# Values two units behind the scores, and the turns of shifts and values moved

## What was changed

`values(q)` is issued two units behind `scores(q)` instead of one, with three buffers of poth instead of two; flat has three instead of four. The turned values go to a bank named in TURN_BANK, which is bank 7 only for groups 0, 1 and 7, so that for the others the next values wait only for the copy out of bank 7. `turn_shift` is issued between the wide products (whose maxima VectorE takes) and the distance products of the next unit, instead of ahead of both. The cross projection is issued among the first 20 units. On GpSimd the cut of the gate weights and the bias of the cross values are moved ahead of the loop, the mask's steps up by some units. Tile 0's steps in the loop come a little earlier, and after the loop its cross values and output come before the last turn of values.

```diff
 UNITS = 2 * B * G
-FLAT = 4
+FLAT = 3
+
+LAG = 2
+POTH = LAG + 1
 AHEAD = 20
...
+
+TURN_BANK = (7, 7, 2, 2, 2, 2, 0, 7)
 
...
         mt = sb("mt", [2 * H, 3, 2, NP, B], BF16)
-        cpat = sb("cpat", [P, S // 2])
         x2T = sb("x2T", [P, 2, TOK], F32R)
...
             xT_sb = sb("xT_sb", [P, B, S], stack=life)
+            cpat = sb("cpat", [P, S // 2], stack=life)
             q32 = sb("q32", [P, 2, B, P], stack=life)
...
             vw = sb("vw", [P, V_RUN + 32 - VC], stack=life)
-            poth = sb("poth", [P, 2, K4, P], stack=life)
+            poth = sb("poth", [P, POTH, K4, P], stack=life)
             table = sb("table", [P, T_WIDE], BF16, stack=life)
...
 
+            def turn_shift(n):
+                pe.wait_ge(negm_done, n + 1)
+                turn(ps[0:2 * H, 2, 0:P], negm[:, n].rearrange("p e h -> p (e h)"), ident).then_inc(negm_turned, 1)
+
...
                 if g == 0 and u >= G:
+                    turn_shift(u // G - 1)
                     pe.wait_ge(negm_copied, u // G)
...
-
-            def turn_shift(n):
-                pe.wait_ge(negm_done, n + 1)
-                turn(ps[0:2 * H, 2, 0:P], negm[:, n].rearrange("p e h -> p (e h)"), ident).then_inc(negm_turned, 1)
 
...
                 if g == 0 and q >= G:
-                    pe.wait_ge(pv_kept, q // G)
+                    pe.wait_ge(pv_kept if TURN_BANK[q // G - 1] == 7 else pv_copied, q // G)
                 for side in range(2):
...
                         at = ((variant * B + b) * H + h) * VC
-                        p = R[f][:, h * B + b, :] if side == 0 else poth[:, q % 2, k, :]
+                        p = R[f][:, h * B + b, :] if side == 0 else poth[:, q % POTH, k, :]
                         last = mm(ps[32 * k:32 * k + 32, 7, g * P:(g + 1) * P], vw[:, at:at + 32], p,
...
                 pe.wait_ge(pv_copied, n + 1)
+                if n == 2:
+                    pe.wait_ge(dist_read, UNITS)
+                    pe.wait_ge(negm_copied, 2 * B)
+                elif TURN_BANK[n] == 2:
+                    pe.wait_ge(pv_kept, n)
+                elif TURN_BANK[n] == 0:
+                    pe.wait_ge(qT_copied, 1)
                 for g in range(G):
-                    last = mm(ps[:, 7, g * K4 * VC:(g + 1) * K4 * VC], pvc[:, g * P:(g + 1) * P],
+                    last = mm(ps[:, TURN_BANK[n], g * K4 * VC:(g + 1) * K4 * VC], pvc[:, g * P:(g + 1) * P],
                               con[:, SEL:SEL + K4 * VC], start=True, stop=True)
...
                 pe.wait_ge(qT_copied, f + 1)
+                if f == 0:
+                    pe.wait_ge(pv_kept, TURN_BANK.index(0))
                 for b in range(B):
...
-
+                if f == 0 and n == 0:
+                    pe.wait_ge(pv_kept, TURN_BANK.index(0) + 1)
                 for b in range(2 * n, 2 * n + 2):
...
             for u in range(AHEAD):
-                if u % G == 0 and u >= G:
-                    turn_shift(u // G - 1)
                 natural(u)
...
                     relative(REL_FIRST + u)
-            cross_projection()
+                elif REL_FIRST + u == 2 * REL_GROUPS:
+                    cross_projection()
             for q in range(UNITS):
                 scores(q)
-                if q % G == 0 and q + AHEAD <= UNITS:
-                    turn_shift((q + AHEAD) // G - 1)
-                if q >= G and q % G == 1:
+                if q + AHEAD == UNITS:
+                    turn_shift(2 * B - 1)
+                if q == 23:
+                    attention_out(0)
+                if q == 25:
+                    turn_x(0, 0)
+                if q == 26:
+                    cross_q(0)
+                if q >= G + LAG and q % G == LAG:
                     turn_values(q // G - 1)
...
                     natural(q + AHEAD)
-                if q == 23:
-                    turn_heads(0)
-                if q == 24:
-                    attention_out(0)
-                if q == 27:
-                    turn_x(0, 0)
-                if q >= 1:
-                    values(q - 1)
+                if q >= LAG:
+                    values(q - LAG)
                 if q in PE_RV:
                     relative_values(0, PE_RV.index(q))
-                if q == 27:
-                    cross_q(0)
-                if q == 28:
+                if q == 22:
+                    turn_heads(0)
+                if q == 26:
                     cross_scores(0)
-                if q == 31:
+                if q == 30:
                     turn_probabilities(0, 0)
+            turn_probabilities(0, 1)
+            values(UNITS - 2)
+            cross_values(0)
             values(UNITS - 1)
-            turn_probabilities(0, 1)
+            cross_out(0)
             turn_values(2 * B - 1)
-            cross_values(0)
             relative_values(1, 1)
-            cross_out(0)
             relative_values(1, 0)
...
                 act.wait_ge(other_added, q + 1)
-                if q >= 2:
-                    act.wait_ge(pv_done, q - 1)
-                    act.wait_ge(border_kept, q - 1)
-                run(poth[:, q % 2].rearrange("p k i -> p (k i)"), ps[:, bank_of("unit", q) + 1, :], ACT.Exp,
+                if q >= POTH:
+                    act.wait_ge(pv_done, q - POTH + 1)
+                    act.wait_ge(border_kept, q - POTH + 1)
+                run(poth[:, q % POTH].rearrange("p k i -> p (k i)"), ps[:, bank_of("unit", q) + 1, :], ACT.Exp,
                     scale=float(DK) ** -0.5).then_inc(exp_other, 1)
...
                 act.wait_ge(pv_done, G * (n + 1))
+                if n >= 1:
+                    act.wait_ge(pv_turned, n)
                 run(pvc[:], ps[:, 7, :], ACT.Copy).then_inc(pv_copied, 1)
...
                     copy_shift((n + 1 - REL_FIRST) // G - 1)
+                if n == 14:
+                    copy_gate_weights()
             copy_cross_values()
...
                     copy_shift((q + AHEAD) // G - 1)
+                if q == 26:
+                    copy_q(0)
                 probabilities(q)
-                if q >= G and q % G == 0:
+                if q >= G and q % G == LAG - 1:
                     copy_values(q // G - 1)
-                if q == 13:
-                    copy_gate_weights()
                 if q in PE_RV:
...
                     copy_heads(0)
-                if q == 26:
+                if q == 25:
                     copy_x(0, 0)
-                if q == 27:
-                    copy_q(0)
+                if q == 28:
+                    cross_exp(0, 0)
                 if q == 29:
-                    cross_exp(0, 0)
+                    cross_exp(0, 1)
                 if q == 30:
-                    cross_exp(0, 1)
-            copy_probabilities(0, 0)
+                    copy_probabilities(0, 0)
+            copy_probabilities(0, 1)
+            copy_context(0)
             copy_values(2 * B - 1)
-            copy_probabilities(0, 1)
             copy_hidden_weights(0, 0)
             copy_hidden_weights(0, 1)
-            copy_context(0)
             copy_relative_values(1, 1)
...
                 gp.tensor_copy(border_tile(f, b, g),
-                               poth[:, q % 2].rearrange("p k (e i) -> p k e i", e=2)[:, :, :, k:k + NX]
+                               poth[:, q % POTH].rearrange("p k (e i) -> p k e i", e=2)[:, :, :, k:k + NX]
                                ).then_inc(border_kept, 1)
...
                 cut_shift(n)
-            for q in range(3):
+                if n == 2:
+                    lower_gate_weights(0)
+                    lower_gate_weights(1)
+            for q in range(FLAT):
                 flatten(q)
+            bias_values()
             for q in range(UNITS):
...
                     centre_slide()
-                if q == 13:
-                    bias_values()
-                if 14 <= q < 16:
-                    lower_gate_weights(q - 14)
-                if q == 22:
+                if q == 20:
                     first_residual(0)
-                if q == 24:
+                if q == 23:
                     reciprocal_deviation(0, 0, 0)
-                if q == 25:
                     reciprocal_deviation(0, 0, 1)
-                if q == 26:
-                    first_residual(1)
+                if q in (21, 22):
+                    turn_mask(0, q - 21)
+                if q in (24, 25):
+                    turn_mask(0, q - 22)
                 if q == 27:
                     second_residual(0)
-                if 25 <= q < 29:
-                    turn_mask(0, q - 25)
-
+            first_residual(1)
             reciprocal_deviation(1, 0, 0)
...
                 v.tensor_copy(pvs[:, n // B, n % B * H:(n % B + 1) * H, :],
-                              ps[:, 7, 0:H * VC].rearrange("p (h c) -> p h c", c=VC)).then_inc(pv_kept, 1)
+                              ps[:, TURN_BANK[n], 0:H * VC].rearrange("p (h c) -> p h c", c=VC)).then_inc(pv_kept, 1)
 
...
                 if p == 0 and layer == 1:
```

(26 more changed lines are left out.)

## The computation

```python
Q = (x @ Wq.T).reshape(B, S, H, dk); K = (x @ Wk.T).reshape(B, S, H, dk); V = (x @ Wv.T).reshape(B, S, H, dk)
rel_idx = jnp.clip(pos[None, :] - pos[:, None], -MAX_REL, MAX_REL) + MAX_REL      # MAX_REL = 32
scores = (jnp.einsum('bihd,bjhd->bhij', Q, K) + jnp.einsum('bihd,ijd->bhij', Q, rel_k_emb[rel_idx])) * inv_sqrt_dk
attn = jax.nn.softmax(scores, axis=-1)
ctx = jnp.einsum('bhij,bjhd->bihd', attn, V) + jnp.einsum('bhij,ijd->bihd', attn, rel_v_emb[rel_idx])
x = _layernorm(x + ctx.reshape(B, S, D) @ Wo.T + b_o)
x = _layernorm(x + cross_attention(x, ctx_1024, ctx_1024, mask))                # one head of 128
h = gelu(tlin(gelu(tlin(silu(tlin(x, w1)) * tlin(x, w2), h1)), h2))             # hidden width 512
x = _layernorm(x + tlin(h, w3))
```

## Baseline

| | before |
|---|---|
| median of 3 runs, us | 257.64 |
| profiled execution, us | 257.65 |
| span of its trace, us | 255.8 |
| TensorE matmuls (PE) busy | 203.7 us, 80% |
| VectorE (DVE) busy | 163.4 us, 64% |
| ScalarE (ACT) busy | 126.3 us, 49% |
| GpSimd (POOL) busy | 88.5 us, 35% |
| chain that ended last | PE 42%, DVE 31%, ACT 9%, POOL 6%, DMA 5%, issue 4% |

### Its profile

The page is one execution under the profiler, slowest core; times in us unless marked ns, Lnnn a source line. Parts: engine busy times, 40 slices in busy tenths (PEclk is TensorE's granted clock), DMA queues, the critical chain, the costliest instruction groups (busy, mean ns, idle before and its releaser), DMA issues.

```text
span 255.8 us, 4788 instructions
## 1 busy us (share of the span) xinstructions
PE 203.7 (80%) x1906; PEld 150.2 (59%) x1906; DVE 163.4 (64%) x353; ACT 126.3 (49%) x197; POOL 88.5 (35%) x149
## 2 busy tenths in 40 slices
PE   1962977776979778995989599766799999789990
PEld 0442745545647656754766375544577888468790
DVE  6994888887999993439795446868344152532605
ACT  2431656563555546737557572444569324555220
POOL 7540022221764628816579302511600020000303
PEclk9995699999999996899799889799599999999999
DMA  5789678301000001013230400200000000000101
GB/s 155 218 228 229 178 199 271 100 3 31 0 5 3 0 3 26 7 25 143 49 120 0 161 8 1 82 0 3 0 0 0 0 4 0 0 0 3 41 1 41
DMA packets 13774, 14.95 MB, mean 58 GB/s; under 512 B 1592, under 2 KB 10936, under 8 KB 13368
## 3 DMA queue, kind: packets, MB, share of 16 engines
q1 hardware_dynamic: 13560, 13.86, 18.5%
q10 hardware_dynamic: 192, 0.79, 1.3%
HBM read 12.34 MB, written 2.29 MB: 57 GB/s over the span
## 4 chain that ended last, share of the span: by engine, by line
PE 42%; DVE 31%; ACT 9%; POOL 6%; DMA 5%; issue 4%; SPq 2%; POOLq 0%; DVEq 0%
PE ps L668 14%; DVE mq L1203 11%; PE ps L524 4%; PE ps L560 4%; PE ps L653 4%; DVE mr L1206 3%; PE ps L531 3%; DVE q_st L1157 3%; DMA q_st<-q_way 2%; PE ps L505 2%; DVE R L1226 2%; POOL silu L1085 2%; PE ps L621 1%; PE ps L679 1%; PE ps L465 1%
## 5 line engine op out<-in xcount | busy, mean ns | idle before, releaser
L668 PE MATMUL ps<-hid,h_upper 128*128 128x512 f32 x128 | 43.0, 418 | 3.3 <-DVE hid L1348 1.6
L1203 DVE TENSOR_REDUCE mq<-ps 128x2 f32<-128x512 f32 x64 | 41.0, 681 | 7.0 <-PE ps L481 6.9
L1065 POOL TENSOR_SCALAR rstd<-mv 128x2 f32<-128x2 f32 x12 | 3.7, 305 | 84.2 <-DVE mv L1296 84.0
L668 PEld LDWEIGHTS ps<-hid,h_upper 128*128 128x128 f32 x128 | 24.3, 197 | 11.1 <-DVE hid L1348 3.0
L836 ACT ACTIVATE poth<-ps 128x512 f32<-128x512 f32 x32 | 19.0, 592 | 22.7 <-DVE ps L1223 22.7
L481 PE MATMUL ps<-k_st,q_st 128*128 128x256 bf16 x128 | 23.9, 288 | 3.8 <-DVE mq L1203 3.7
L668 PE MATMUL ps<-hid,h_lower 128*128 128x512 f32 x64 | 25.7, 402 | 0.0
L821 ACT ACTIVATE R<-ps 128x1024 f32<-128x1024 f32 x16 | 16.3, 1025 | 17.7 <-PE ps L465 17.7
L1050 POOL COPY flat<-q_st 128x512 bf16<-128x512 bf16 x32 | 21.4, 675 | 6.3 <-DMA q_st<-m_way 6.3
L505 PE MATMUL ps<-flat,k_st 128*128 128x128 bf16 x256 | 21.5, 232 | 1.3 <-POOL flat L1050 1.3
L1226 DVE TENSOR_TENSOR R<-ps,R 128x512 f32<-128x512 f32 x32 | 21.9, 683 | 0.3
(11 more groups left out here) (146 smaller groups left out, 421.4 us busy)
## 6 DMA issues: line engine op xcount, KB each, us to landing
k_st<-k_way SPq DMA_DIRECT2D x18, 128.0 KB, 3.1
h_whole<-in_h SPq DMA_DIRECT2D x2, 1024.0 KB, 5.1
q_st<-q_way SPq DMA_DIRECT2D x12, 128.0 KB, 3.4
q_way<-q_part SPq DMA_DIRECT2D x4, 192.0 KB, 3.7
k_way<-k_part SPq DMA_DIRECT2D x4, 192.0 KB, 3.9
k_st<-k_way ACTq DMA_DIRECT2D x6, 128.0 KB, 4.7
slide<-in_relv SPq DMA_DIRECT2D x1, 768.0 KB, 4.9
xT_sb<-in_xT SPq DMA_DIRECT2D x2, 256.0 KB, 3.6
```

The lines of the kernel that those rows point to most:

```text
L668: last = mm(ps[:, BANKS[f][o], :], h_part[layer][m][:, c:c + P], hid[f][:, layer, a, k, :], start=(k == 0 and n == 0), stop=(k == NO - 1 a ...
L1203: v.tensor_reduce(mq[:, at, h:h + 2], ps[:, n % 2, :].rearrange("p (h j) -> p h j", h=2), AX.X, ALU.max).then_inc(nat_read, 1)
```

## Measured

New time over old: 1.0172, so slower.

| | before | after |
|---|---|---|
| median, us | 257.45 (256.84 to 258.1, 4 runs) | 261.71 (260.22 to 263.92, 4 runs) |
| ratio | | 1.0172, 95% interval 1.0093 to 1.0251 |
| profiled execution, us | 257.65 | 260.22 |
| its span, us | 255.8 | 258.4 |
| its mean granted clock | 0.931 | 0.932 |

The account below looks back on a forecast made before the run. VectorE's maxima were taken to set the pace before the loop, VectorE to be nearly full from 64 to 95 us, TensorE to bound 95 to 160 us: 257.6 - 1.3 - 0.7 - 5 = 250.6 us, range 247 to 255 us.

Parts of the forecast that it names:

- First term: Before the loop: turning the shift behind the wide products saves up to 1.8 us at three groups; 1.3 us taken.
- My worry that the cut of the gate weights on GpSimd would hold up the fourth shift: Before the loop: GpSimd cuts the gate weights just before the fourth shift and may be late; 1.3 us left of 1.8.
- Second term: From 64 to 95 us: VectorE is busy 29.56 of 31.00 us, only 1.4 us can be had; 0.7 us taken.
- Third term: From 95 to 160 us: most of 8.4 us of waits goes, some comes back through tile 0's chain; 5 us taken.
- Nothing changes behind 160 us: After 160 us, to the kernel's end: no gain or loss was counted.
- The clock, the strongest way to the other side: From 95 to 160 us: clock a seventh lower costs about 8 us, kernel near 259 us; chance of slower 0.07.

## Looking back

### Why the prediction was wrong

I forecast 250.6 us, a gain of 7 us, from three terms; the kernel took 261.7 us against 257.4 us.

**The main cause.** The change is four parts in one, and three of them, which were to save or hide waits of TensorE, lose more than the first gives. That first part by itself (the shift turned between the two products of the first pass, GpSimd's steps and the cross projection moved, banks of their own for the turned values) made the kernel 0.986 of before. Values two units behind the scores instead of one brought it to 0.998, tile 0's steps moved up to 1.011, and the new order behind the loop to 1.017. With the lag of two taken out of the full change it was at 1.004, with the lag and the order behind the loop taken out at 0.997. In the traces the loss is seen from the scores of unit 16, the first of tile 1, to the first product of the gated network: 63.80 us instead of 58.11 us.

A step is known to 0.5 to 1.0%, so the order behind the loop is the least certain of the three, and tile 0's steps put back alone in the full change brought nothing (1.018). What in the first part wins is not settled. With the lag and the banks put into the kernel before, it took 1.001 of its time, and the rest of the first part added to that took it to 0.998 only. If the parts add up, this is an estimated 1.1% for the banks and 0.3% for the earlier start; no run has the banks alone.

**First term, 1.3 us before the loop: right in kind, too large.** I put the stop at each turned shift at 0.6 us; turning the shift behind the wide products saved 0.32 us at each of three shifts (20.77 us from the first to the fourth instead of 21.74 us). The loop's first unit was flattened at 62.28 us instead of 63.32 us, and that the sum is 1.0 us is in part luck: the first shift came 0.42 us earlier on its own, and 0.35 us was lost again behind the fourth. My worry that the cut of the gate weights on GpSimd would hold up the fourth shift was idle: GpSimd began on that shift at 54.43 us, right behind ScalarE's copy of it.

**Second term, 0.7 us in the stretch ruled by VectorE: not seen.** The last shift was turned at 93.99 us instead of 95.23 us, 1.24 us earlier, of which 1.04 us came from the start of the loop. That leaves 0.2 us, less than this distance differs between the kernels tried (31.1 to 32.6 us from the first flattened unit to the last turned shift).

**Third term, 5 us of TensorE's waits from 95 to 160 us: this step failed.** I added up TensorE's waits for exponentials (4.5 us) and kept values (1.5 us) and VectorE's wait for the mask (2.4 us) and took most of these 8.4 us as won. TensorE's idle time in the stretch grew instead, from 9.5 us to 12.3 us. The sum itself counts one wait twice, as these rows of the kernel before show:

```profile
142.66 0.69 DVE L1316 SCALAR_TENSOR_TENSOR sc<-ps,silu 128x512 f32<-128x512 f32 x1 [2.35 <-POOL silu L1085]
144.31 0.60 ACT L836 ACTIVATE poth<-ps 128x512 f32<-128x512 f32 x1 [2.57 <-DVE ps L1223]
145.68 0.66 PE L524 MATMUL ps<-R,vw 128*32 128x128 f32 x8 [2.90 <-ACT R L840]
```

VectorE waits 2.35 us for the mask, ScalarE's exponentials behind it 2.57 us for VectorE, and TensorE 2.90 us for these: the 2.4 us for the mask are in the 4.5 us already, so 6.0 us of TensorE's waits were there to win. The first part by itself did take some idle time away, 8.04 instead of 9.37 us from the scores of unit 16 to the first gate product. With all four parts it was 11.25 us. And I didn't ask what each would be followed by. Three things stood there:

- The shift of tile 1. It leaves VectorE at about 94 us and comes back placed through two DMAs at 102.1 us, and the scores of unit 16 can't start before. In the kernel before they were placed at 103.3 us and flattened by GpSimd (0.66 us) at 103.95 us, and TensorE came to them at 104.43 us, 0.5 us later. So apart from the 1.2 us by which the shift itself came earlier, only about 0.5 us of what was saved ahead of it could be won. After the change TensorE stood 2.70 us for it.
- VectorE's and ScalarE's queues. Between 114 and 123 us VectorE works through tile 0's transposes and sums (8.82 of 9.00 us busy; in the kernel before 8.85 us). The exponentials wait behind them, and ScalarE's copy of the values stood behind the exponentials of the last unit but one that had been scored. So TensorE, whose values lag two units, waited 2.65 us at the turn of the values for a unit that lags one. The Trainium skill states in "PSUM — Partial Sum Buffer", section "Engine vs sequencer instructions", that the queues of ScalarE, VectorE and GpSimd are strictly first in, first out; the trace agrees, since the copy began at 121.09 us, behind the exponential that began at 120.56 us and took 0.63 us, while the values that it copies had been done since 117.8 us. With the copy moved ahead of the exponentials the ratio fell from 1.017 to 1.009, and with the old order behind the loop from 1.011 to 1.003: 0.8% both times, the second time by more than the intervals. TensorE's wait then moved to the turn of tile 0's heads, 2.77 us for VectorE. This wait is not the whole cost of the lag: the kernel before with the lag and the banks has it too (2.64 us) and took 1.001.
- Tile 0's chain. With its steps one or two units earlier there was too little between the attention output and the turn of x: TensorE waited 1.28 us for the normed rows, where it had waited 0.17 us, and 0.98 us for the copied x, where it had not waited.

**"Nothing changes behind 160 us" failed too.** From the turn of x for the gated network to its first product went 3.59 us before and 4.53 us after. VectorE's chain shows why: it now keeps the last turned values (0.23 us) and takes their reciprocals (0.55 us) between the norm and the cut of x2T, which the first gate product waits for. That was a change of order on the path itself, and I had put it at nothing; with the old order the kernel took 1.011 instead of 1.017, and without the lag 0.997 instead of 1.004.

**The clock, the strongest way to the other side, was half right.** The mean granted clock of the profiled executions is the same, 0.931 and 0.932, and the window from 95 to 160 us has 0.89 in both, so it didn't fall in sum. (My figure for it was a little low as well: 55.49 us of matmul at a clock lower by a seventh take 9.2 us more, not 8 us.) Where it was low moved. These are the windows from the scores of unit 16 to the first gate product, of the kernel before and of the one after (length, busy time of TensorE, its weight loads, VectorE, ScalarE, GpSimd, then the granted clock):

```profile
104.43:162.54 58.11, 48.74 (x668) 34.54 (x665) 36.72 (x87) 34.76 (x60) 29.14 (x50) 0.94 0.20 65
```

```profile
102.81:166.61 63.80, 52.55 (x681) 37.27 (x681) 37.57 (x87) 34.52 (x59) 28.93 (x48) 0.89 0.19 59
```

The stretch grew by 5.7 us: 3.8 us of matmuls that took longer (one more unit of values among them, 0.6 us at full clock and 1.0 us at half) and 1.9 us of idle time (11.25 instead of 9.37 us). Of the kernel's 2.6 us in these two traces it is the only part that lost: unit 16 came 1.6 us earlier, and behind the first gate product, where both kernels run the same products, the kernel after took 91.79 us instead of 93.26 us at a granted clock of 0.96 instead of 0.94. In the kernel before a long piece of half clock fell on the time ahead of the placed shift, where the work could have ended 0.5 us sooner at most (these are the windows up to that point, clock 0.64 and 1.00):

```profile
95.00:104.43 9.43, 8.00 (x97) 5.79 (x97) 4.18 (x10) 5.69 (x11) 6.63 (x11) 0.64 0.09 23
```

```profile
95.00:102.81 7.81, 4.31 (x80) 3.22 (x77) 3.05 (x7) 4.49 (x9) 3.51 (x10) 1.00 0.11 27
```

After the change TensorE ran at full clock up to there, stood, and had more of the half clock behind it, where TensorE was needed. The same is seen between the first part alone and the first part with the lag: TensorE's idle time in that stretch is the same (8.04 and 8.05 us), the granted clock is 0.94 and 0.89. It is not seen where tile 0's steps are moved up and the order behind the loop is the old one: there the clock is 0.89 without the lag and with it, and the idle time grows from 9.27 us to 10.48 us. The gain of the first part alone has the clock in it too: of 2.6 us, 2.1 us lie behind the first gate product, at 0.97 instead of 0.94. These are single traces of each kernel. No run held the clock fixed, so how much of each step's gain or loss is the clock and how much is waits stays open.

### What to carry to other kernels

- A wait on the engine that sets the pace is worth only what lies between it and the next thing that this engine must wait for. Ahead of each point where data comes back by DMA, read how late the engine is there now (here 0.5 us behind the last step that it needs); unless the data comes sooner, no more can be won before it.
- A wait of one engine can be the wait of another, seen further down the chain. Follow it back before adding the two (here 2.4 us for the mask were counted beside the 2.9 us that they cause).
- When one consumer is put further behind, go through every in-order queue between producer and consumer. One copy left behind a younger unit's work takes the distance away again; moved ahead of it, it gave 0.8%, though the wait partly went elsewhere.
- A change made of several moves should be timed move by move: here, in the order in which they were added, one was worth 1.4% and three others cost 3.1% together. And what goes along with two of the moves (here the banks for the turned values) needs a run of its own.

### What was not expected of the hardware

TensorE's granted clock went to half of full speed (1.2 instead of 2.4 GHz) in several pieces in the middle of busy stretches. In the kernel before it was 0.50 from 121.60 to 125.00 us, with TensorE busy all the time, behind 8.20 us at full clock with TensorE busy for 5.45 us:

```profile
121.60:125.00 3.40, 3.40 (x48) 2.40 (x40) 3.10 (x6) 1.23 (x2) 1.17 (x3) 0.50 0.02 5
```

From 95 to 104.43 us of the same trace it was 0.64 with TensorE busy for 8.00 of 9.43 us, and from 118.47 to 133.57 us of the kernel after 0.77 with TensorE busy for 10.92 of 15.10 us, behind 5.57 of 6.31 us at full clock. The mean of an execution of one and the same kernel varied between runs: the kernel before took 255.2 us at 0.956 and 258.6 us at 0.925. Where such a piece falls relative to a wait that is there anyway may be worth as much as the waits that were being removed; that is argued from single traces and not shown by a run.
